# Where the down weights are scaled and split in a two-layer attention kernel

## The diff under test

The scaling of DN on GpSimd moves from ahead of the last first-layer probabilities to behind the up rows of the feed-forward. Its high parts on ScalarE move from behind GU's to ahead of the sigmoid, and its low parts on VectorE from behind GU's to the place behind the quantised inner rows, where r0's stood. r0's low parts move behind the second layer's row split. DN gets two semaphores of its own (`dn_hi`, `dn_lo`), and TensorE starts the down product with both blocks of the high part and waits for the low part block by block. The load of B, which goes into the raw buffer of DN, waits for `dn_lo`.

```diff
--- before.py
+++ after.py
@@ -85,7 +85,8 @@
 USED = [f"o{_u}" for _u in UNITS_SPLIT] + SECOND_SPLIT
 
 FOLDED = ["A", "B"]
-PARTS = [(n, h) for n in SPLIT for h in range(2)]
+
+MADE = [n for n in SPLIT if n != "DN"]
 
 KEYS_QUERIES = ["K0", "q0", "q1", "q2", "K1"] + [f"q{g}" for g in range(3, G0)]
 PROJ = [n for n in WHOLE if n[0] in "KVq"] + ["KX", "VX", "KL", "r0", "VL", "r1", "r2", "r3"]
@@ -189,7 +190,7 @@
             "weighted", "folded", "fold_mm", "fold_taken", "kernel_hi", "kernel_lo", "ae_hi", "ae_lo", "ax_copied", "ax_turned", "adapted", "y_added", "x_biased", "y_final", "out_ready"]}
         f = {n: sem(f"ffn_{n}") for n in [
             "centred", "xb", "xb_act", "xs_gate", "xs_up", "amax", "scale", "rscale", "q_gate", "q_up", "qT_gate", "qT_up",
-            "qT_gate_ok", "qT_up_ok", "gate_mm", "up_mm", "residual", "gate", "gate_s", "up", "sigmoid", "inter", "clipped", "xs_inter", "iq", "down"]}
+            "qT_gate_ok", "qT_up_ok", "gate_mm", "up_mm", "residual", "gate", "gate_s", "up", "sigmoid", "inter", "clipped", "xs_inter", "iq", "dn_hi", "dn_lo", "down"]}
         r_loaded = {n: sem(f"{n}_loaded") for n, _ in ROW_PARTS}
         taken = [s["proj_taken0"], s["proj_taken1"]]
 
@@ -239,11 +240,11 @@
 
         def halves_done(name, h):
 
-            return 2 * SPLIT.index(name) + h + 1
+            return 2 * MADE.index(name) + h + 1
 
         def split_done(eng, name):
 
-            eng.wait_ge(s["w_lo"], halves_done(name, 1))
+            eng.wait_ge(*((f["dn_lo"], 2) if name == "DN" else (s["w_lo"], halves_done(name, 1))))
 
         def proj(name, cols=512):
             return ps_proj[:, PROJ.index(name) % 2, 0:cols]
@@ -671,12 +672,14 @@
             pe.wait_ge(f["iq"], 1)
             pe_turn(pe, "inter", [gate_xs[:, k * P:k * P + P] for k in range(INTER // P)])
             dn_h, dn_l = parts("DN")
-            split_done(pe, "DN")
             pe_warm(pe, 2)
             pe.wait_ge(s["turn_taken"], TURNS.index("inter") + 1)
+            pe.wait_ge(f["dn_hi"], 2)
             for n, (dst, cc) in enumerate(out_parts(ps_p)):
                 for k in range(INTER // P):
                     pe.matmul(dst, iqT_int[:, k, :], dn_h[:, k, cc], start=k == 0, stop=False)
+                for k in range(INTER // P):
+                    pe.wait_ge(f["dn_lo"], k + 1)
                     last = pe.matmul(dst, iqT_int[:, k, :], dn_l[:, k, cc], start=False, stop=k == INTER // P - 1)
                 last.then_inc(f["down"], 1)
 
@@ -751,7 +754,7 @@
             n = SPLIT.index(name)
             if n >= RING_SLOTS:
                 act.wait_ge(*used(SPLIT[n - RING_SLOTS]))
-            act.activation(half(parts(name)[0], h), half(raw_view(name), h), ACT.Copy).then_inc(s["w_hi"], 1)
+            act.activation(half(parts(name)[0], h), half(raw_view(name), h), ACT.Copy).then_inc(f["dn_hi"] if name == "DN" else s["w_hi"], 1)
 
         def act_x_copy(act):
 
@@ -897,7 +900,7 @@
             act_pT(act, G0 - 1)
             act_hi(act, "o6", 1)
             act_attn(act, G0 - 1)
-            for name in ("GU", "DN", "KX"):
+            for name in ("GU", "KX"):
                 for h in range(2):
                     act_hi(act, name, h)
 
@@ -915,6 +918,8 @@
                 act.wait_ge(f["qT_gate"], h + 1)
                 act.activation(q_int[:, 0, KE // 2 * h:KE // 2 * h + KE // 2, :], ps, ACT.Copy, bias=-ROUND).then_inc(f["qT_gate_ok"], 1)
 
+            for h in range(2):
+                act_hi(act, "DN", h)
             act.wait_ge(f["gate"], 1)
             act.activation(e_out, g_out, ACT.Sigmoid).then_inc(f["sigmoid"], 1)
 
@@ -972,13 +977,13 @@
 
         def half_lo(eng, name, h):
 
-            eng.wait_ge(s["w_hi"], halves_done(name, h))
+            eng.wait_ge(*((f["dn_hi"], h + 1) if name == "DN" else (s["w_hi"], halves_done(name, h))))
             ph, pl = parts(name)
             return sub_lo(eng, half(pl, h), half(raw_view(name), h), half(ph, h))
 
         def dve_lo(dve, name, *which):
             for h in which:
-                half_lo(dve, name, h).then_inc(s["w_lo"], 1)
+                half_lo(dve, name, h).then_inc(f["dn_lo"] if name == "DN" else s["w_lo"], 1)
 
         def dve_norm(dve, n):
 
@@ -1155,7 +1160,7 @@
             dve.tensor_reduce(amax[:, 2:3], xi, AX, ALU.max, apply_absolute_value=True).then_inc(f["amax"], 1)
             dve_scales(dve, slice(2, 3), 2)
             dve.tensor_scalar(xi, xi, rscale[:, 2:3], ROUND, ALU.mult, ALU.add).then_inc(f["iq"], 1)
-            dve_lo(dve, "r0", 0, 1)
+            dve_lo(dve, "DN", 0, 1)
             dve.wait_ge(f["residual"], 1)
             for n, (src, cc) in enumerate(out_parts(ps_p)):
                 dve.wait_ge(f["down"], n + 1)
@@ -1198,13 +1203,13 @@
             dve_rows_lo(dve, G0 - 2)
             dve_lo(dve, "o6", 0, 1)
             dve_lo(dve, "GU", 0, 1)
-            dve_lo(dve, "DN", 0, 1)
             dve_lo(dve, "KX", 0, 1)
             dve.wait_ge(*used("o7"))
             dve_norm(dve, 2)
             dve_feed_forward(dve)
             dve_norm(dve, 3)
             dve_rows(dve, 2)
+            dve_lo(dve, "r0", 0, 1)
             dve_lo(dve, "VX", 0, 1)
             dve_lo(dve, "r1", 0)
             dve_query(dve, 0)
@@ -1317,14 +1322,14 @@
             for i in range(3, G0):
                 pool_rotate(pool, f"q{i}")
                 pool_probs(pool, i - 1)
-            for h in range(2):
-                pool_scale(pool, "DN", h, row["s_down"])
             pool_probs(pool, G0 - 1)
             pool_root(pool, 2)
             for cc, done in ((LEFT, f["xb"]), (RIGHT, f["xb_act"])):
                 pool.wait_ge(done, 1)
                 pool.wait_ge(r_loaded["inv_up"], 16)
                 pool.tensor_tensor(up_xs[:, cc], xb[:, cc], row["inv_up"][:, cc], ALU.mult).then_inc(f["xs_up"], 1)
+            for h in range(2):
+                pool_scale(pool, "DN", h, row["s_down"])
             pool_root(pool, 3)
             for c in range(KE):
                 pool_weigh(pool, "A", c)
```

## What the kernel has to compute

```python
x = x + L0_xattn(layernorm(x), ctx, ctx, pos, mask, Wq, Wk, Wv, Wo)      # 32 heads of 128, rotary positions
x = x + L0_ffn(layernorm(x), ...)                                       # int8-like, below
x = x + L1_xattn(layernorm(x), ctx, Wq, Wk, Wv, Wo)                     # 16 heads of 96, 4 key groups
x = x + L1_ffn(layernorm(x), gate, kernel, bias, lora_A, lora_B, lora_A_shared, lora_B_shared)

def L0_ffn(x, w_gate, s_wgate, w_up, s_wup, w_down, s_wdown, inv_gate, inv_up, inv_inter):
    x_flat = x.astype(bfloat16)
    qg, sg = dynamic_quant(x_flat, inv_gate)      # scale by the row's largest value, round
    qu, su = dynamic_quant(x_flat, inv_up)
    gate_out = quant_gemm(qg, sg, w_gate, s_wgate)
    up_out = quant_gemm(qu, su, w_up, s_wup)
    inter = clip(silu(gate_out) * up_out, -10, 10).astype(bfloat16)
    qi, si = dynamic_quant(inter, inv_inter)
    return quant_gemm(qi, si, w_down, s_wdown)    # (qi @ w_down.T) * si * s_wdown
```

## Where the time went without the edit

| what | value |
|---|---|
| time, median of 3 runs | 164.83 us (163.61 to 165.04) |
| the profiled execution's own time | 163.66 us |
| its span, slowest core | 161.9 us (cores 159.1 to 161.9) |
| PE busy | 150.3 us, 93% |
| DVE busy | 100.9 us, 62% |
| ACT busy | 76.6 us, 47% |
| POOL busy | 55.5 us, 34% |
| read from memory | 35.87 MB, mean 223 GB/s over the span |
| granted TensorE clock, slowest core | 0.989 |

### One profiled run, no edit

The page is one execution under the profiler, slowest core; times in us unless marked ns, Lnnn a source line. Parts: engine busy times, 40 slices in busy tenths (PEclk is TensorE's granted clock), DMA queues, the critical chain, the costliest instruction groups (busy, mean ns, idle before and its releaser), DMA issues.

```text
span 161.9 us, 2623 instructions; the slowest of 8 cores (159.1 to 161.9 us)
## 1 busy us (share of the span) xinstructions
PE 150.3 (93%) x909; PEld 120.0 (74%) x909; DVE 100.9 (62%) x181; ACT 76.6 (47%) x201; POOL 55.5 (34%) x51
## 2 busy tenths in 40 slices
PE   6992999999999999999988998799899999999892
PEld 6981679998949797979765754677699996564581
DVE  0700505765676777878699798789869746632453
ACT  3010010025353636363696993677289598753020
POOL 1400301421440403031296004100899689392010
PEclk9998699999999999999999999999999999999999
DMA  4999899999999999999999999779917000000001
GB/s 103 259 182 352 181 368 206 343 315 325 289 348 330 321 330 323 296 322 323 310 283 314 327 321 314 282 256 313 345 54 249 18 2 0 4 0 0 0 0 65
DMA packets 13037, 36.30 MB, mean 224 GB/s; under 512 B 2336, under 2 KB 2848, under 8 KB 13024
## 3 DMA queue, kind: packets, MB, share of 16 engines
q1 hardware_dynamic: 12832, 35.74, 70.8%
q10 hardware_dynamic: 144, 0.26, 0.5%
q0 software_dynamic: 48, 0.13, 0.2%
HBM read 35.87 MB, written 0.26 MB: 223 GB/s over the span
## 4 chain that ended last, share of the span: by engine, by line
PE 65%; DVE 11%; issue 10%; DMA 8%; ACT 2%; POOL 1%; DVEq 0%; ACTq 0%; POOLq 0%
PE ps_proj L410 20%; PE ps_y L520 7%; DMA rope<-table,pos_at 7%; PE ps_proj L374 5%; PE ps_a L491 4%; PE ps_s L458 4%; DVE ring_l L971 3%; PE ps_y L507 2%; PE ps_proj L388 2%; PE ps_proj L389 2%; PE ps_proj L393 2%; PE ps_y L511 2%; PE ps_y L508 2%; PE ps_p L474 2%; DMA pos_raw<-pos 2%
## 5 line engine op out<-in xcount | busy, mean ns | idle before, releaser
L971 DVE TENSOR_TENSOR ring_l<-raw,ring_h 128x1024 fp32r<-128x1024 f32 (+2 forms) x28 | 32.6, 1191 | 3.9 <-ACT ring_h L754 3.8
L410 PEld LDWEIGHTS ps_proj<-x_f,raw 128*128 128x128 f32 x256 | 29.9, 192 | 1.5 <-issue 1.3
L410 PE MATMUL ps_proj<-x_f,raw 128*128 128x128 f32 x256 | 30.9, 277 | 0.0
L1267 POOL TENSOR_TENSOR qT<-staged,sines 128x512 f32<-128x512 f32 x8 | 10.2, 1280 | 41.0 <-DVE sines L1053 41.0
L754 ACT ACTIVATE ring_h<-raw 128x1024 fp32r<-128x1024 f32 (+2 forms) x26 | 23.5, 950 | 0.0
L808 ACT ACTIVATE sm<-sm,negmax 128x64 f32<-128x64 f32 x32 | 10.7, 336 | 23.3 <-DVE negmax L1073 23.3
L1050 DVE TENSOR_TENSOR staged<-ps_proj,ropeT 128x512 f32<-128x512 f32 x10 | 6.9, 692 | 21.0 <-PE ps_proj L410 12.3
L520 PE MATMUL ps_y<-raw,at 128*128 128x512 f32 x32 | 15.4, 598 | 0.0
L1281 POOL TENSOR_SCALAR raw<-raw,gates 128x512 f32<-128x512 f32 x8 | 14.3, 1801 | 0.0
L1053 DVE TENSOR_TENSOR sines<-ps_proj,ropeT 64x512 f32<-64x512 f32 x20 | 13.8, 688 | 0.3
L1298 POOL TENSOR_TENSOR sm<-sm,rinv 128x256 f32<-128x256 f32 (+1 forms) x12 | 9.9, 829 | 11.2 <-DVE rinv L1078 11.2
(11 more groups left out here) (181 smaller groups left out, 274.6 us busy)
## 6 DMA issues: line engine op xcount, KB each, us to landing
raw<-w_q SPq DMA_DIRECT2D x16, 512.0 KB, 20.7
raw<-w_o SPq DMA_DIRECT2D x16, 512.0 KB, 20.4
raw<-w_r SPq DMA_DIRECT2D x8, 384.0 KB, 15.3
raw<-w_V SPq DMA_DIRECT2D x4, 512.0 KB, 17.0
raw<-w_p SPq DMA_DIRECT2D x4, 512.0 KB, 10.3
raw<-w_K SPq DMA_DIRECT2D x4, 256.0 KB, 5.8
raw<-w_K SPq DMA_DIRECT2D x2, 512.0 KB, 18.9
raw<-w_GU SPq DMA_DIRECT2D x2, 512.0 KB, 18.3
```

What stands on the lines that cost most here:

```text
L410: last = pe.matmul(proj(name)[:, i * P:i * P + P], w_[:, k, i * P:i * P + P], src[:, k, :], start=k == 0 and i == 0, stop=k == KE - 1 and ...
L971: return eng.tensor_tensor(dst, src, hi.bitcast(F32), ALU.subtract)
```

## Expected

TensorE, busy for 93% of the span, was taken as the bound, so only its waits could change. Gains of 0.7 us against a loss of 0.8 us gave about +0.1 us: 164.9 us, within 163.8 to 166.4.

## On the chip

New time over old: 1.0167, so slower.

| | before | after |
|---|---|---|
| time, median of 5 runs | 164.78 us (163.61 to 165.04) | 167.32 us (167.03 to 167.78) |
| ratio after to before | | 1.0167, 95% interval 1.012 to 1.0214 |
| the profiled execution's own time | 163.66 us | 167.03 us |
| its spans by core | 159.1 to 161.9 us | 161.1 to 165.2 us |
| cores whose mean granted clock is 0.99 or lower | 2 of 8 | 5 of 8 |

The kernel became 1.7% slower.

A forecast was written before the change was run, and what follows sets the result against it.

The forecast's parts named there:

- So +0.5 to +1.0 us: Before the first second-layer probabilities: late adapter loads start GpSimd's weighing about 2.6 us later, costing TensorE 0.5 to 1.0 us.
- in parallel with that: Second layer's start: r0's split behind the rows delays the first query's turn by 0.2 us, alongside the late-load loss.
- The stronger rival: Adapter loads land 2 us later still, GpSimd holds TensorE 2.8 us, time 166.9 us; slower by over 1% given 0.17.
- First layer's end, a gain of 0.6 us: First layer's end: without the scaling, two VectorE splits take about 2.4 us, not 3.76; TensorE's 0.60 us wait vanishes.
- Feed-forward, 0.1 us of gain: Between quantised rows and down results: the down weights' split, about 1.2 us, replaces r0's 1.82 us; only 0.1 us returns.

## Afterwards

### Why the prediction was wrong

The prediction was 164.9 us, within 163.8 to 166.4, about no change. Measured were 167.32 us and a ratio of 1.0167.

**The main cause.** The down weights leave their raw buffer only in the feed-forward, so the load of B into that buffer is issued at 110.3 us and not at 93.8 (core 7), and the adapter's four small loads behind it in the same in-order queue are late with it. GpSimd cannot weigh without them, it starts 3.2 to 5.3 us late, and TensorE waits 0.86 or 2.4 us for the first second-layer probabilities. With only those four loads issued ahead of the held one, the changed kernel took 163.92 us against 163.36 before on the same chip, a ratio of 1.0019. The net loss thus hangs on the order of the load queue: with the loads early, the arithmetic that was moved costs nothing that is clear of the noise. How dear the late loads are depends on one more part of the change, r0's split, as follows.

**The step that failed** is the term "So +0.5 to +1.0 us" for the late adapter loads, with r0's split counted "in parallel with that". The mechanism was seen; its size was off twice. First, the weighing was put 2.6 us late, from an estimate of when the loads land (116.5 us) made on one core; the traces show 3.2 us on the best cores and 5.3 on the worst. Second, r0's split behind the rows was taken to add nothing beside the late loads, and it does. With B held back alone in the kernel before, the six pieces of the weighing took 9.52 us and TensorE waited 0.95 us; with r0's split moved as well they took 10.92 us from the same start and it waited 2.40 us (both on core 7). So the pieces last about as long as was assumed (11.2 us before, 10.5 to 11.5 after), but with r0's split beside them; with B held alone, a late weighing was a shorter one (9.3 to 10.4 us). With r0's split behind the rows VectorE has no gap left where before it stood idle for 1.18 us after VX's split, and its next two splits start about 0.45 us later, 118.41 us in place of 117.96 for the first of them in those two runs. The stage ahead of the probabilities came out 1.5 or 2.6 us longer, where 0.5 to 1.0 was summed.

**The stronger rival was written down and given 0.17.** The prediction's sentence on the slower side had GpSimd hold TensorE for 2.8 us and 166.9 us in the end; five of eight cores waited 2.4 us. That its time lies so near 167.32 us is in part luck: it had no term for the 1.0 us lost in the feed-forward, none for the clock, and too small a gain at the first layer's end. The time is that of the slowest core, so a wait that only some cores have counts in full. A sum made on one core's rows should have leant to that side.

**First layer's end, a gain of 0.6 us by taking the scaling away from beside VectorE's splits: right in kind, too small.** The two splits took 2.35 us (2.4 predicted), TensorE's wait of 0.60 us went, and the stretch was 1.0 us shorter on core 7: the product that had waited came 0.8 us earlier behind the row at which the stretch begins (3.65 us in place of 4.46), and the turn of the last first-layer probabilities just behind it gained the other 0.2 (5.04 in place of 6.04).

**Feed-forward, 0.1 us of gain: wrong.** The scaling was held to be free there because ScalarE needs it only 2 us later. What it does to VectorE beside it was not priced, although a like effect was the whole argument at the first layer's end. The two quantising steps went from 0.62 to 1.37 us and the row scales from 0.17 to 0.44, both on the chain, and the stage from 2.62 to 3.65 us: 1.0 us lost. On two of the eight cores the granted clock fell behind it as well, 1.4 to 1.5 us more, though neither was the slowest. The 0.1 us itself did not come: the down weights' split was 0.53 us shorter than r0's, but VectorE then waited 0.61 us for TensorE. With the scaling back at its old place the quantising steps and the splits were as before, and the ratio stayed at 1.0165, so gain and loss cancel within the noise. The Trainium skill, "SBUF — State Buffer", section "Who interferes with whom", says that VectorE and GpSimd share a pair of ports under an exclusive lock, that `tensor_scalar` can take it and `tensor_reduce` on trn2 never does. The trace agrees: the second reduction of the same stretch lies wholly beside the scaling and takes 0.68 us with and without it, the `tensor_scalar` pair does not keep its time.

**The clock was in no term.** Behind the 2.4 us wait the granted clock fell to half on three of five cores. In stretches of core 7 after the change (length, then the busy time of PE, PEld, DVE, ACT and POOL, the granted clock, the share of the DMA engines and their GB/s):

```profile
130.00:132.00 2.00, 1.19 (x10) 1.19 (x11) 0.00 (x0) 0.50 (x2) 2.00 (x2) 0.96 0.91 332
132.00:134.00 2.00, 2.00 (x8) 1.81 (x7) 0.01 (x1) 1.96 (x10) 1.84 (x2) 0.50 0.10 39
134.00:136.00 2.00, 2.00 (x9) 1.62 (x8) 0.69 (x3) 0.52 (x2) 1.74 (x2) 0.68 0.02 6
136.00:138.00 2.00, 2.00 (x18) 1.95 (x17) 1.71 (x5) 1.60 (x5) 1.92 (x3) 1.00 0.00 0
```

A clock of 0.50 is the 1.2 GHz level, 1.00 the 2.4 GHz one; the Trainium skill, "TensorE: Matmul & The Clock Gate", section "What's actually happening", names these two states, and the rows show both. TensorE had been idle for 2.41 us just before. The stage took 26.10 us on this core against 24.68 on a core without a fall: 1.4 us on top of the wait, on the slowest core. With TensorE kept busy by filler in that wait no core's clock fell there.

**Sum on core 7:** -1.0 at the first layer's end, +1.0 in the feed-forward, +2.6 ahead of the probabilities, +1.4 by the clock behind them: +4.0 us. Its span went from 159.7 to 165.2 us; the other 1.5 us lie ahead of all that the change touches (80.76 and 82.27 us at the same row of TensorE), where this core's clock fell in its first 12 us after the change and not before. The kernel before has such an early fall too, on other cores: its slowest, core 6, had 161.9 us with one.

### What to carry to other kernels

A buffer that is freed later delays not only its own next load but everything behind that load in an in-order queue (here four small loads, which made nearly all of the 1.7%): list what follows, and put small loads that gate an engine ahead of any load that may have to wait. When work is moved to another engine's "idle" slot, price what it does to its neighbours there as well as whether it is in time. Where every core must finish, ask how a wait varies from core to core, and whether it is long enough for TensorE's clock to fall behind it.

### What the runs showed of the hardware

- The same six weighing pieces on GpSimd took 9.52 us (started 4.8 us late, with r0's split at its old place), 10.92 us (as late, with r0's split behind the rows) and 13.08 us (not late, r0's split behind the rows, in the changed kernel with the adapter's loads early). What differs beside them is VectorE's work.
- In every kernel with late adapter loads and r0's split behind the rows (the one with the filler aside), TensorE's wait at the probabilities came in two steps, 0.86 or 2.4 us, without a value between, although the weighing started anywhere from 2.9 to 5.3 us late. The pieces ended on every core at one of two distances behind the first product of the second layer's keys. That GpSimd's pieces have to fit into gaps of VectorE's work would explain it; this was not isolated.
- A fall of the granted clock is not certain behind a given wait: behind 2.4 us it came on three of five cores in the changed kernel, on three of three when the scaling was back at its old place, on one of three in the kernel before with B held and r0's split moved. In the feed-forward it came on two of eight cores in the changed kernel (ahead of whose quantised rows TensorE had waited 1.28 and 2.12 us), on one of eight with the adapter's loads early, on none of eight with the filler, and on none of 40 in the five kernels in which the scaling is not beside the quantising steps.
- Sixteen 128x128 products of the identity in f32 took 3.74 us and show as 32 records.
- The load of the last layer's first weights (1 MB in two halves) was issued at about the same time in every kernel, 118 to 123 us. Its halves landed 4.4 to 6.1 us after their issue before the change and 10.5 to 13.3 us after it, when B had been issued only about 11 us ahead of it, and not 25.
